# Autocorrelation in a decoder kernel: exchanged queries by ACT copies instead of a second projection

**Profiler page.** The page is one execution under the profiler, slowest core; times in us unless marked ns, Lnnn a source line. Parts: engine busy times, 40 slices in busy tenths (PEclk is TensorE's granted clock), DMA queues, the critical chain, the costliest instruction groups (busy, mean ns, idle before and its releaser), DMA issues.

```text
span 534.9 us, 13758 instructions
## 1 busy us (share of the span) xinstructions
PE 463.5 (87%) x5520; PEld 375.0 (70%) x5520; DVE 342.3 (64%) x958; ACT 241.9 (45%) x510; POOL 210.2 (39%) x245
## 2 busy tenths in 40 slices
PE   2799999999999899999999999999696664999950
PEld 1577877777777667889989989777596453767630
DVE  5656777777787553666766766666696888653114
ACT  3767666676655535555555455222122000255520
POOL 3636859679960541500000001032662101757630
PEclk9899999999999999999999999999699695699995
DMA  7991061210000210130000000010042200144407
GB/s 221 390 351 63 3 191 50 81 43 4 2 3 2 59 46 1 25 72 0 0 0 0 0 0 1 1 39 1 2 154 82 86 2 0 44 114 130 130 25 235
DMA packets 26796, 35.48 MB, mean 66 GB/s; under 512 B 5293, under 2 KB 18809, under 8 KB 26489
## 3 DMA queue, kind: packets, MB, share of 16 engines
q1 hardware_dynamic: 23720, 30.48, 17.5%
q0 software_dynamic: 1280, 2.71, 1.9%
q10 hardware_dynamic: 1744, 1.58, 0.9%
HBM read 29.17 MB, written 5.58 MB: 65 GB/s over the span
## 4 chain that ended last, share of the span: by engine, by line
PE 69%; DVE 17%; issue 6%; ACT 3%; POOL 3%; DMA 3%; SPq 0%; POOLq 0%; DVEq 0%; ACTq 0%
PE bank L1353 8%; PE bank L723 6%; PE bank L1407 5%; PE bank L703 5%; PE bank L1943 5%; DVE at_nmax L552 4%; PE bank L697 4%; PE bank L684 4%; PE bank L1395 3%; PE bank L1421 3%; PE bank L1935 3%; PE bank L778 3%; PE bank L1384 3%; PE bank L766 2%; DVE mo_reached L2031 2%
## 5 line engine op out<-in xcount | busy, mean ns | idle before, releaser
L552 DVE TENSOR_REDUCE at_nmax<-bank 128x4 bf16<-128x512 f32 x128 | 82.4, 686 | 42.3 <-PE bank L684 42.3
L473 ACT ACTIVATE at_p<-bank 128x512 f32<-128x512 f32 x128 | 69.2, 596 | 38.6 <-PE bank L703 38.6
L104 POOL TENSOR_TENSOR var<-var,eps 128x4 f32<-128x4 f32 (+1 forms) x10 | 2.2, 223 | 144.2 <-DVE var L97 144.2
L697 PE MATMUL bank<-ident_b,at_nmax 128*128 128x128 bf16 x512 | 42.6, 221 | 4.4 <-DVE at_nmax L552 3.6
L697 PEld LDWEIGHTS bank<-ident_b,at_nmax 128*128 128x128 bf16 x512 | 30.7, 98 | 18.9 <-issue 9.6
L1774 POOL DMA_INDIRECT mo_rows<-mo_table,mo_src_row x20 | 23.2, 1158 | 43.5 <-DVE mo_dst_row L2108 38.7
L723 PE MATMUL bank<-at_p,at_v 128*32 128x128 f32 x1024 | 34.7, 276 | 0.5 <-DVE x L569 0.5
L1943 PE MATMUL bank<-mo_w,mo_h 128*128 128x128 f32 (+1 forms) x192 | 33.2, 294 | 0.3
L1943 PEld LDWEIGHTS bank<-mo_w,mo_h 128*128 128x128 f32 (+1 forms) x192 | 23.2, 171 | 12.0 <-issue 7.1
L1407 PE MATMUL bank<-li_v,li_am 128*128 128x65 f32 x256 | 30.4, 272 | 0.4 <-issue 0.4
L154 PE MATMUL bank<-ident_b 128*128 128x128 bf16 x320 | 28.7, 256 | 2.2 <-DVE au_pick L1211 2.1
(11 more groups left out here) (282 smaller groups left out, 1187.0 us busy)
## 6 DMA issues: line engine op xcount, KB each, us to landing
fo_w<-in_up_stages SPq DMA_DIRECT2D x9, 512.0 KB, 8.9
fo_w<-in_down_stages SPq DMA_DIRECT2D x9, 512.0 KB, 4.7
at_k_ctx<-in_ctx_heads SPq DMA_DIRECT2D x1, 4096.0 KB, 21.5
mo_w<-in_L_ffn_W SPq DMA_DIRECT2D x16, 256.0 KB, 3.1
mo_planes<-mo_zeros SPq DMA_DIRECT2D x1, 2048.0 KB, 7.5
mo_table<-mo_n SPq DMA_DIRECT2D x1, 1088.0 KB, 4.0
x<-in_x SPq DMA_DIRECT2D x4, 256.0 KB, 3.6
au_ctx<-in_ctx SPq DMA_DIRECT2D x4, 256.0 KB, 3.3
```

The lines of the kernel that those rows point to most:

```text
L473: act.activation(m.p[:, s % 2, J * g:J * g + J, :], bank_t[g][:, :].rearrange("p (j t) -> p j t", j=J), ACT.Exp, scale=scale).then_inc(exp ...
L552: dve.tensor_reduce(m.nmax[:, J * g:J * g + J], bank_s[g % 2][:, :].rearrange("p (j t) -> p j t", j=J), AX.X, ALU.max, negate=True).then_i ...
L697: pe.matmul(bank_t[g][:, j * T:(j + 1) * T], m.nmax[:, h:h + 1].to_broadcast([T, T]), core.ident_b[:, :], start=(j == 0), stop=False, skip ...
```

**Starting point.**

| | us |
|---|---|
| median of 3 runs | 535.95 (535.3 to 538.47) |
| the profiled execution | 536.77 |
| its span in the profile | 534.9 |
| PE busy | 463.5 (87%) |
| DVE busy | 342.3 (64%) |
| ACT busy | 241.9 (45%) |
| POOL busy | 210.2 (39%) |

**Task.**

```python
Q = _linear(query, Wq, bq).reshape(Bx, Lx, H, DK).transpose(0, 2, 1, 3)
K = _linear(key, Wk, bk).reshape(Bx, Lx, H, DK).transpose(0, 2, 1, 3)
V = _linear(value, Wv, bv).reshape(Bx, Lx, H, DK).transpose(0, 2, 1, 3)
Qf = jnp.fft.rfft(Q, axis=2)
Kf = jnp.fft.rfft(K, axis=2)
corr = jnp.fft.irfft(Qf * jnp.conj(Kf), n=Lx, axis=2)
corr_mean = corr.mean(axis=-1)
top_k = min(max(1, int(FACTOR * math.log(Lx + 1))), Lx)
top_w, top_idx = jax.lax.top_k(corr_mean, top_k)
```

**Patch.** The two matmuls of the exchanged queries and their bank are gone. VectorE adds the query bias first and then the key bias; ACT copies the biased queries twice, 64 partitions each, from `q_sp` to the other half of a new tile `q_turned`; the cross product reads `q_turned` and comes after the normalisation of the group after next. The freed bank gives values two banks by parity. The order of TensorE's work in the groups becomes the plain one.

```diff
-    bank_x, bank_vv = core.bank[4], core.bank[5]
+    bank_vv = core.bank[4:6]
+    q_turned = sb("au_q_turned", [T, 2, Q, D])
...
-        def correlate(g, par):
+        def add_biases(g, par):
             dve.wait_ge(projected, Q * (g + 1))
             if g >= 2:
                 dve.wait_ge(paired, g - 1)
+                dve.wait_ge(exchanged, 2 * (g - 1))
+            dve.tensor_tensor(q_sp[:, par, :, :], four(bank_qq[par][:, :]), bias[0][:, :, :], ALU.add)\
+                .then_inc(q_biased, 1)
             dve.tensor_tensor(k_sp5[:, par, :, :], four(bank_kk[par][:, :]), bias[1][:, :, :], ALU.add)\
                 .then_inc(k_biased, 1)
+
+        def cross(g, par):
             dve.wait_ge(k_biased, g + 1)
-            dve.tensor_tensor(prod[:, par, 1, :, :], four(bank_x[:, :]), k_sp5[:, par, :, :], ALU.mult)\
+            dve.wait_ge(exchanged, 2 * (g + 1))
+            dve.tensor_tensor(prod[:, par, 1, :, :], q_turned[:, par, :, :], k_sp5[:, par, :, :], ALU.mult)\
                 .then_inc(crossed, 1)
-            dve.tensor_tensor(q_sp[:, par, :, :], four(bank_qq[par][:, :]), bias[0][:, :, :], ALU.add)\
-                .then_inc(q_biased, 1)
...
         for g in range(groups):
-            correlate(g, g % 2)
+            add_biases(g, g % 2)
             if g + 2 < groups:
                 dve.wait_ge(transformed, Q * (g + 1))
                 au_prepare(g + 2, g % 2)
+            cross(g, g % 2)
             head_sums(g, g % 2)
...
-            pool.wait_ge(q_biased, g + 1)
+            pool.wait_ge(k_biased, g + 1)
...
-            act.activation(v_sp[:, Q * g:Q * g + Q, :], four(bank_vv[:, :]), ACT.Copy).then_inc(v_copied5, 1)
+            act.activation(v_sp[:, Q * g:Q * g + Q, :], four(bank_vv[g % 2][:, :]), ACT.Copy).then_inc(v_copied5, 1)
+
+        def exchange(g):
+
+            act.wait_ge(q_biased, g + 1)
+            if g >= 2:
+                act.wait_ge(crossed, g - 1)
+            for r in range(2):
+                act.activation(q_turned[64 * r:64 * r + 64, g % 2, :, :], q_sp[64 - 64 * r:128 - 64 * r, g % 2, :, :],
+                               ACT.Copy).then_inc(exchanged, 1)
 
         for b in range(B):
             copy_transforms(b)
-            if b and b % Q == 0:
+            if b >= Q and b % Q == 0:
                 copy_values(b // Q - 1)
+            if b >= Q and b % Q == 2:
+                exchange(b // Q - 1)
+        exchange(groups - 1)
         copy_values(groups - 1)
...
-            if i == 0 and g >= 1:
-                pe.wait_ge(v_copied5, g)
-            pe.matmul(bank_vv[:, cols], z[:, b % 2, T:2 * T], wv[:, :], start=True, stop=True)
-            if i == 0 and g >= 1:
-                pe.wait_ge(crossed, g)
-            for r in range(2):
-                mm = pe.matmul(bank_x[64 * r:64 * r + 64, cols], z[:, b % 2, 64 - 64 * r:128 - 64 * r], wq[:, :],
-                               start=True, stop=True)
-            mm.then_inc(projected, 1)
+            if i == 0 and g >= 2:
+                pe.wait_ge(v_copied5, g - 1)
+            pe.matmul(bank_vv[g % 2][:, i * D:(i + 1) * D], z[:, b % 2, T:2 * T], wv[:, :], start=True, stop=True)\
+                .then_inc(projected, 1)
...
-        for g in range(1, groups):
-            b = Q * g
-            project_kq5(b)
-            transform(b + 1)
-            project_kq5(b + 1)
-            project_vx5(b)
-            transform(b + 2)
-            project_vx5(b + 1)
-            project_kq5(b + 2)
-            transform(b + 3)
-            project_vx5(b + 2)
-            if b + Q < B:
-                transform(b + Q)
-            project_kq5(b + 3)
-            project_vx5(b + 3)
+        for b in range(Q, B):
+            if b + 1 < B:
+                transform(b + 1)
+            project_kq5(b)
+            project_v5(b)
```

More of the change, by code:

```diff
@@ L987, in linear_and_correlation @@
         "gated out_done x_done")
-    (au_var, au_rstd, au_stat, au_normed, transformed, z_copied, projected, k_biased, q_biased, crossed,
+    (au_var, au_rstd, au_stat, au_normed, transformed, z_copied, projected, k_biased, q_biased, exchanged, crossed,
      paired, v_copied5, v_biased, summed, corr_done, corr_copied, top, idx, coded, w_sum, w_exp,
@@ L992, in linear_and_correlation @@
         "au",
-        "var rstd stat normed transformed z_copied projected k_biased q_biased crossed "
+        "var rstd stat normed transformed z_copied projected k_biased q_biased exchanged crossed "
         "paired v_copied v_biased summed corr_done corr_copied top idx coded w_sum w_exp kernels "
@@ L1464, in project_kq5, with project_v5 @@
             pe.matmul(bank_qq[g % 2][:, cols], z[:, b % 2, 0:T], wq[:, :], start=True, stop=True)
-        def project_vx5(b):
+        def project_v5(b):
             g, i = b // Q, b % Q
-            cols = slice(i * D, (i + 1) * D)
-            if i == 0 and g >= 1:
-                pe.wait_ge(v_copied5, g)
-            pe.matmul(bank_vv[:, cols], z[:, b % 2, T:2 * T], wv[:, :], start=True, stop=True)
-            if i == 0 and g >= 1:
-                pe.wait_ge(crossed, g)
-            for r in range(2):
-                mm = pe.matmul(bank_x[64 * r:64 * r + 64, cols], z[:, b % 2, 64 - 64 * r:128 - 64 * r], wq[:, :],
-                               start=True, stop=True)
-            mm.then_inc(projected, 1)
+            if i == 0 and g >= 2:
+                pe.wait_ge(v_copied5, g - 1)
+            pe.matmul(bank_vv[g % 2][:, i * D:(i + 1) * D], z[:, b % 2, T:2 * T], wv[:, :], start=True, stop=True)\
+                .then_inc(projected, 1)
         attend(B - 1)
@@ L1483, in tensor @@
         project_kq5(0)
-        project_vx5(0)
+        project_v5(0)
         turn_y(B - 1)
@@ L1488, in tensor @@
         project_kq5(1)
-        project_vx5(1)
+        project_v5(1)
         transform(2)
```

**Estimate beforehand.** TensorE limits the stage before, VectorE after. First bias add 1.5 us sooner, groups 22.0 us against 26.5, less 1.1 us for gaps and late copies: 3.4 + 1.5 = 4.9 us won, so 531.0 us, range 528.3 to 535.5.

**Effect.** The kernel now needs 1.1% less time.

| | before | after |
|---|---|---|
| median of the runs, us | 536.12 (535.3 to 538.47, 4 runs) | 530.6 (529.53 to 531.5, 4 runs) |
| span of the profiled execution, us | 534.9 | 529.7 |
| PE busy, us | 463.5 (87%) | 456.2 (86%) |
| DVE busy, us | 342.3 (64%) | 342.7 (65%) |
| ACT busy, us | 241.9 (45%) | 246.4 (47%) |

The ratio of the times is 0.9889, 95% interval 0.9852 to 0.9926: 1.1% faster, by 4.0 to 7.9 us. The ratio is estimated from all runs and is not the quotient of the two medians. The forecast was 531.0 us.

The account below looks back on a forecast made before the run.

Parts of the forecast that it names:

- the chances: For the whole kernel: faster by over 1% 0.42, within 1% 0.50, slower by over 1% 0.08.
- The first bias add 1.5 us sooner: VectorE's first bias add, at 350.52 us before, comes about 1.5 us sooner, as sequences 1 to 3 lie ahead of it.
- The price of 0.49 us for each of three sequences: TensorE's projections: the exchanged projection costs some 0.49 us a sequence, from 0.79 us less 0.30 for the value load.
- VectorE takes over, with 6.3 us in groups 0 and 1 and 4.7 in groups 2 and 3: After the first bias add VectorE is the limit, TensorE's group shrinking to about 5 us; groups 2 and 3 lack normalisations.
- The sum of the terms: VectorE's four groups, 6.3 + 6.3 + 4.7 + 4.7 = 22.0 us, against 26.5 us before (350.52 to 377.06 us).
- The cross product beside GpSimd: Groups 2 and 3: reading two SBUF tiles while GpSimd does too, it takes 1.56 us instead of 0.69.
- The exposed wait for the ACT copies: Groups 2 and 3: two copies of 0.60 us each, 0.7 hidden by the second bias add, leave 0.5 us exposed.
- 1.1 us taken off for gaps and late ACT copies: Taken off the stage's gain: gaps, and late copies holding back the transforms behind them in ACT's queue.
- The way to the other side: Groups 2 and 3: the clock halves during projections, TensorE's 4.4 us a group doubles, 8.8 us more, kernel about 540 us.

**Why the prediction was right.**

**Main cause.** The exchanged projection was TensorE time on a stage that TensorE limited: with two matmuls a sequence put back into the changed kernel, the stage took 28.8 us instead of 23.8, and with them left out of the kernel before, 25.2 us instead of 31.1. So 5.0 to 5.9 us of the stage's 7.3 us are the projection, and 1.3 to 2.3 us what else the change has (the plain order, two value banks, the order on VectorE). These lengths are from one trace of each kernel. The forecast of 531.0 us met a median of 530.6; the chances had put more on a change within 1% (0.50) than on faster by over 1% (0.42), and the measured ratio is 1.1% with an interval from 0.7 to 1.5%.

**The first bias add 1.5 us sooner.** From the last variance of the linear attention it came after 3.05 us instead of 4.57, which is 1.52 us. The price of 0.49 us for each of three sequences was a little low and came out right because of where the add lies: in both kernels with the projection a sequence is 0.57 us longer, of which the last 0.1 us is a gap behind the first full-width matmul that follows the two half ones. Where the half ones end a sequence, as before the change, this gap behind the last of the three comes too late to hold back the add. With the projection put back into the changed kernel, ahead of the value projection, the add came 1.70 us later.

**VectorE takes over, with 6.3 us in groups 0 and 1 and 4.7 in groups 2 and 3.** Measured were 6.02, 5.98, 4.34 and 4.43 us. The mechanism is shown by the run with GpSimd's value bias moved out of the way: the normalisations shortened by 1.0 us and the groups by 0.9 us, which they do only if VectorE sets them. In groups 2 and 3 GpSimd's product shares the limit: with the ACT copies left out, VectorE's sums waited 1.22 us for it and the stage was no shorter. The sum of the terms was 22.0 us, 20.8 were measured. Two terms of groups 2 and 3 were mis-sized, against each other. The cross product beside GpSimd was priced at 1.56 us, from a stage where each engine has several such products one behind another; here it took 1.07 us, since it began when GpSimd's product had 0.52 us of its 1.26 left. The exposed wait for the ACT copies was priced at 0.5 us and was 0.82: the two copies took 1.28 us instead of 1.20, began 0.12 us after the start of the second bias add, and the cross product followed 0.1 us behind them. In all groups consecutive VectorE operations overlap in the records by about 0.1 us each, so that adding their durations gives too much; this is the whole difference in groups 0 and 1.

**1.1 us taken off for gaps and late ACT copies.** This did not come. The late copies did hold back a transform and TensorE stood for 1.70 us in group 2, but TensorE's last projection ended at 366.5 us and VectorE came to the bias add of that group at 367.48, so there was room; with the copies left out altogether the stage was as long, 23.9 us against 23.8. This and the terms above make the stage 2.4 us better than forecast: 7.3 us won instead of 4.9.

**The total was nearer than its terms, and that is partly luck.** The forecast was 4.9 us for a stage that gained 7.3. The spans differ by 5.2 us only, because the profiled execution after came 2.1 us later into the stage, two stops of 0.90 and 1.06 us of TensorE in unchanged code among it. The measured ratio allows 4.0 to 7.9 us, which holds both 4.9 and 7.3. Whether changed kernels meet such stops more often is open: line 90 came at 345.3 to 346.1 us in four of six traces and at 348.0 and 348.1 us in the other two, of which one is the kernel after and the other the changed kernel with the projection put back, where one stop of 0.54 us shows in the same attention. Both are built on the changed kernel, but so are two of the four early ones; the medians alone do not settle it.

**The banks.** The prediction gave the second value bank and TensorE's new order nothing of their own. With the projection in place they and VectorE's new order are worth 2.3 us: TensorE's weight loads waited 2.7 us for the copies of the spectra in the old order and 0.2 us in the new one, which puts a whole projection between a transform and the use of its copy. So the order is the likely cause, though no run changed it alone. In the trace before, no wait is put down to the single banks themselves; whether the plain order would work as well with one value bank was not tried.

**The way to the other side, a clock that falls during the projections.** TensorE did get holes, and the granted clock did fall earlier, but not early enough, as the kernel after's windows show (window, length, busy of PE, PEld, DVE, ACT, POOL, granted clock, DMA share, GB/s):

```profile
366.00:367.00 1.00, 0.98 (x9) 0.79 (x8) 0.97 (x2) 0.00 (x0) 1.00 (x1) 1.00 0.07 16
367.00:368.00 1.00, 0.00 (x0) 0.00 (x0) 1.00 (x2) 0.00 (x0) 0.43 (x1) 1.00 0.00 0
368.00:369.00 1.00, 0.18 (x2) 0.19 (x3) 0.76 (x2) 0.78 (x2) 0.16 (x1) 0.84 0.00 0
369.00:370.00 1.00, 1.00 (x12) 1.00 (x10) 0.42 (x1) 0.97 (x3) 1.00 (x1) 0.50 0.00 0
```

The last projection ended at 366.5 us; the clock stood at its full level of 2.4 GHz until 368 us and was at 1.2 GHz from 369 us. Before the change it fell between 375 and 376 us, in the wait behind the projections:

```profile
375.00:376.00 1.00, 0.00 (x0) 0.00 (x0) 0.16 (x1) 0.00 (x0) 1.00 (x2) 0.83 0.00 0
```

The forecast had read 372 us from the coarse row of slices. In both kernels the clock fell after the last projection. It stayed at 1.2 GHz for longer after the change (until between 382 and 383 us, before until between 385 and 386 us), yet from the last sums to the end both kernels take 157.8 us.

**What to carry to other kernels.**

When matmul time is taken from a stage that TensorE limits, the gain is not the time removed (16 x 0.57 = 9 us here) but the distance to the next engine's own chain: add up that chain per group, with the durations it has beside its neighbours, and stop there (5.9 us with the projection alone left out, 7.3 with the whole change). A wait that ends last in a trace need not be worth its length: behind the 0.82 us wait for ACT stood one for GpSimd, and only leaving the copies out showed it. Where an engine feeds others, order its queue so that a full unit of other work lies between a transform and the use of its copy; that, with a second bank and VectorE's new order, was worth up to 2.3 us without any TensorE work removed.

**What the runs showed of the hardware.**

- Two fp32 matmuls with 64 output partitions each cost more than one with 128. Put back, they made a sequence 0.57 us longer (1.68 us against 1.11 from one value projection to the next), where a full fp32 projection takes 0.22 us from start to start; the next full one began 0.37 us after their start, and the change to and from the half width showed as gaps of about 0.1 us each.
- An ACT copy of 64 partitions to the other 64 took 0.63 us for 512 fp32 columns, against 0.60 us for a copy of 128 partitions from PSUM: half the partitions show no saving, though the two copies read from different memories, and two in a row are 1.28 us.
- GpSimd's add on a single partition (512 columns, 1.26 us) was as long as one on 128 and slowed VectorE as much: with it moved away the normalisations took 2.06 instead of 3.03 us, and where GpSimd did nothing beside them (at 337.99 us of the kernel after), 1.10 us. A single normalisation took 0.33 to 1.31 us.
- VectorE and GpSimd hold each other up in turn when each has two inputs in SBUF: cross product first, GpSimd's product took 1.77 instead of 1.26 us; GpSimd first, the cross product took 1.07 instead of 0.68 us. The head sums (one input) took 1.22 us with GpSimd beside them or not. By the Trainium skill, SBUF — State Buffer, section "Who interferes with whom", a VectorE instruction with two SBUF inputs contends with a GpSimd instruction that reads SBUF, and the order of issue decides which of them blocks. The traces agree: the one that started later is the longer one in each case, by 0.51 us where they overlapped for 0.65 us and by 0.39 us where 0.52 us of the first was left.
